# An eight-sequence attention stage: row maxima handed on in two halves, stacks turned by one-pass products

### What is the reference?

```python
q = rope(h @ Wq); k = rope(h @ Wk); v = h @ Wv            # h = layernorm(x)
scores = einsum("bhqd,bhkd->bhqk", q, k) / sqrt(8) + mask
scores = maximum(scores, finfo(float32).min)
attn = einsum("bhqk,bhkd->bhqd", softmax(scores), v)
a_scores = tanh(gate) * softmax(einsum("bhqd,bhkd->bhqk", q, a_k) / sqrt(8))
out = (attn + einsum("bhqk,bhkd->bhqd", a_scores, a_v)) @ Wo
```

### Which lines change?

- The maxima are handed on in two halves of 4 quads. Each has its own pair of small VectorE operations, turn, copy and one transfer (before 4). The first half of b+1 is turned in quad 5 of b, the second half in quad 1 of b+1 itself; its transfer stands in SyncE's queue behind the two weight chunks of b+1.
- Each quad makes one pair of untransposed scores (before: pairs 4 and 5 in quad 4, 6 and 7 in quad 5, none in quads 6 and 7).
- On VectorE the rotation goes behind pair 4 (before 5), and the subtraction that reads the adapter's keys behind pair 6 (before: behind all pairs and maxima).
- The two turns of the maxima become fills, so all fills are numbered in one list, which also alternates the banks. Fill n waits for the readers of fill n-2.
- The stacks are turned by a product of the type float32r with the rounded identity, instead of a float32 transpose.

```diff
-            MX = sc("row_max", [P, 4, 2, 2, QUADS // 2])
-            MXS = sc("max_split", [P, 4, 2, 2, QUADS])
-            MXT = sc("max_t", [P, TOK], F32R)
+            MX = sc("row_max", [P, 2, 2, QUADS // 2, 4])
+            MXS = sc("max_split", [P, 2, 2, 2 * QUADS // 2 * 4])
+            MXT = sc("max_t", [P // 2, TOK], F32R)
...
-            FX, FQK, FV, FA, FQT0, FQT1, FKT0, FAT0, FKT1, FAT1 = range(10)
-
-            PAIRS = ((0,), (1,), (2,), (3,), (4, 5), (6, 7), (), ())
+            FX, FQK, FV, FA, FQT0, FQT1, FKT0, FAT0, FKT1, FAT1, FO0, FO1, FM0, FM1 = range(14)
+
+            @classmethod
+            def fill_order(cls):
+                front = [cls.FX, cls.FQK, cls.FV, cls.FA, cls.FQT0, cls.FQT1, cls.FKT0, cls.FAT0]
+                order = [(f, 0) for f in front + [cls.FKT1, cls.FAT1]]
+                order += [(cls.FX, 1), (cls.FQK, 1), (cls.FV, 1), (cls.FM0, 0), (cls.FA, 1), (cls.FQT0, 1),
+                          (cls.FM1, 0), (cls.FQT1, 1), (cls.FKT0, 1), (cls.FAT0, 1)]
+                for b in range(NSEQ):
+                    if 0 < b + 1 < NSEQ:
+                        order += [(cls.FKT1, b + 1), (cls.FAT1, b + 1)]
+                    if b > 0:
+                        order += [(cls.FM1, b), (cls.FO0, b - 1), (cls.FO1, b - 1)]
+                    if b + 2 < NSEQ:
+                        order += [(f, b + 2) for f in front[:4]]
+                    if b + 1 < NSEQ:
+                        order += [(cls.FM0, b + 1)]
+                    if b + 2 < NSEQ:
+                        order += [(f, b + 2) for f in front[4:]]
+                return order + [(cls.FO0, NSEQ - 1), (cls.FO1, NSEQ - 1)]
...
+            def fill_ready(self, pe, f, b):
+
+                n = self.number[f, b]
+                if n > 1:
+                    pe.wait_ge(self.mread[n % 2], n // 2)
+                return ps[:, 6 + n % 2, :]
...
+                self.used_up(sp, self.FM0 + part, b)
+                sp.dma_start(QB[24:28, 4 * part:4 * part + 4, :, :].bitcast(F32),
+                             MXT[:].bitcast(F32)).then_inc(self.qb[part], 16)
...
                         sp.wait_ge(later_lo, 1 + 2 * b + slot)
                         sp.dma_start(w_raw[:, self.next_weights(b, slot)], w_ffn1[2 * b + slot]
                                      ).then_inc(in_raw[slot], 16)
+                    if b > 0:
+                        self.maxima_blocks_sync(sp, b, 1)
                     if blocks:
-                        for part in range(2):
-                            self.query_blocks_sync(sp, b + 1, 1 - par, part)
-                            self.maxima_blocks_sync(sp, b + 1, part)
+                        self.query_blocks_sync(sp, b + 1, 1 - par, 0)
+                        self.maxima_blocks_sync(sp, b + 1, 0)
+                        self.query_blocks_sync(sp, b + 1, 1 - par, 1)
...
-                    bank = self.fill_ready(pe, half, f)
+                    bank = self.fill_ready(pe, f, b)
                     for q in range(4):
                         g = g0 + q
-                        mm = pe.transpose(bank[:, q * P:(q + 1) * P],
-                                          stack[:, 4 * g:4 * g + 4, :].rearrange("p h d -> p (h d)"), ident[:])
+                        mm = pe.matmul(bank[:, q * P:(q + 1) * P],
+                                       stack[:, 4 * g:4 * g + 4, :].rearrange("p h d -> p (h d)").bitcast(F32R),
+                                       ident_r[:], start=True, stop=True)
                     mm.then_inc(self.mdone, 1)
...
-            def max_tensor(self, pe, b):
-                pe.wait_ge(self.maxed, b + 1)
-                pe.transpose(ps[:, 0, 0:P], MXS[:].rearrange("p t h w n -> p (t h w n)"), ident[:]
-                             ).then_inc(self.mxt, 1)
+            def max_tensor(self, pe, b, part):
+                pe.wait_ge(self.maxed, 2 * b + part + 1)
+                bank = self.fill_ready(pe, self.FM0 + part, b)
+                pe.transpose(bank[0:P // 2, 0:P], MXS[:, part].rearrange("p s n -> p (s n)"), ident[:]
+                             ).then_inc(self.mdone, 1)
...
-                    pe.wait_ge(self.qb[g // 4], 128 * (b + 1))
+                    pe.wait_ge(self.qb[g // 4], 80 * (b + 1))
...
-                        pairs = self.PAIRS[g] if maxima else ()
-                        for m in pairs[:1]:
-                            self.sq_tensor(pe, b + 1, 1 - par, m)
+                        if maxima:
+                            self.sq_tensor(pe, b + 1, 1 - par, g)
                         if g in (0, 1) and late:
                             self.turn_tensor(pe, b + 1, [self.FAT1 if g else self.FKT1])
+                        if g == 1 and out:
+                            self.max_tensor(pe, b, 1)
                         if g == 3 and out:
                             self.project_out_tensor(pe, b - 1)
                         if g == 3 and front:
@@ -1139,18 +1141,14 @@
                             self.project_v_tensor(pe, b + 2)
                         if g == 5 and front:
                             self.project_a_tensor(pe, b + 2)
-                        for m in pairs[1:]:
-                            self.sq_tensor(pe, b + 1, 1 - par, m)
+                        if g == 5 and maxima:
+                            self.max_tensor(pe, b + 1, 0)
                         if g == 6 and front:
-                            self.turn_tensor(pe, b + 2, [self.FQT0])
-                        if g == 6 and maxima:
-                            self.max_tensor(pe, b + 1)
-                        if g == 6 and front:
-                            self.turn_tensor(pe, b + 2, [self.FQT1])
+                            self.turn_tensor(pe, b + 2, [self.FQT0, self.FQT1])
                         if g == 7 and front:
                             self.turn_tensor(pe, b + 2, [self.FKT0, self.FAT0])
 
-                body(0, 0, False, False, True, True)
+                body(0, 0, True, False, True, True)
...
-            def max_scalar(self, act, b):
-                act.wait_ge(self.mxt, b + 1)
-                if b is not FIRST:
-                    for part in range(2):
-                        act.wait_ge(self.qb[part], 128 * b)
-                act.copy(MXT[:], ps[:, 0, 0:P]).then_inc(self.mxt_sb, 1)
+                    act.copy(dst, bank.rearrange(four, q=4)).then_inc(self.read(f, b), 1)
+
+            def max_scalar(self, act, b, part):
+                bank = self.filled(act, self.FM0 + part, b)
+                if part == 1:
+                    act.wait_ge(self.qb[0], 80 * (b + 1))
+                elif b is not FIRST:
+                    act.wait_ge(self.qb[1], 80 * b)
+                act.copy(MXT[:], bank[0:P // 2, 0:P]).then_inc(self.read(self.FM0 + part, b), 1)
...
                         if g == 5 and front:
                             self.project_a_scalar(act, b + 2)
+                        if g == 5 and maxima:
+                            self.max_scalar(act, b + 1, 0)
+                        if g == 5 and front:
                             self.stack_q_scalar(act, b + 2)
                             self.stack_k_scalar(act)
                         if g == 6 and front:
-                            self.turn_scalar(act, b + 2, par, [self.FQT0])
-                        if g == 6 and maxima:
-                            self.max_scalar(act, b + 1)
-                        if g == 6 and front:
-                            self.turn_scalar(act, b + 2, par, [self.FQT1])
+                            self.turn_scalar(act, b + 2, par, [self.FQT0, self.FQT1])
...
+            def max_vector(self, dve, b, part):
+
+                dve.wait_ge(self.sqread, 2 + 16 * b + 8 * (part + 1))
+                if b is not FIRST:
+                    self.filled(dve, self.FM0 + part, b - 1)
+                mx = MX[:, part].rearrange("p w g t -> p (w g t)")
+                dve.tensor_scalar(MXS[:, part, 0].bitcast(F32R), mx, LOWEST, -1.0, ALU.max, ALU.mult
+                                  ).then_inc(self.msteps, 1)
+                dve.wait_ge(self.msteps, 2 * b + part + 1)
+                dve.scalar_tensor_tensor(MXS[:, part, 1], mx, LOWEST, MXS[:, part, 0], ALU.max, ALU.add
+                                         ).then_inc(self.maxed, 1)
...
+                        if m == 3 and maxima:
+                            self.max_vector(dve, b + 1, 0)
                         if m == 3 and out:
                             self.residual_vector(dve, b - 1)
                         if m == 3 and front:
                             self.x_vector(dve, b + 2)
-                        if m == 5 and front:
+                        if m == 4 and front:
                             self.rope_vector(dve, b + 2)
+                        if m == 6 and front:
+                            self.adapter_keys_vector(dve, b + 2)
                     if maxima:
-                        self.max_vector(dve, b + 1)
-                    if front:
```

(116 more changed lines are left out.)

2 lines of the change are left out of this document (removed).

### What did one profiled run look like?

One profiled execution on the slowest core, in us unless ns is written; L12 is line 12 of the kernel. 1 busy time (PEld: TensorE's weight loads), 2 busy tenths in 40 slices (PEclk: granted clock), 3 DMA queues, 4 the chain that ended last, 5 costly groups with the idle time before them and its releaser, 6 DMA issues.

```text
span 760.7 us, 13924 instructions
## 1 busy us (share of the span) xinstructions
PE 662.8 (87%) x5384; PEld 532.6 (70%) x5384; DVE 441.1 (58%) x1427; ACT 312.2 (41%) x599; POOL 187.5 (25%) x224
## 2 busy tenths in 40 slices
PE   2766599999999856898999898899694999999998
PEld 1222399999999744566666666666463888888887
DVE  7999845555555435366576767656334454555453
ACT  2112044444444331465536364554252344444442
POOL 7565420000000032041413233231020222222212
PEclk9999689999999975699999999998696999999999
DMA  5343100000000000112021111112020000000000
GB/s 179 115 140 118 65 21 1 1 1 1 1 1 1 14 12 0 43 36 69 19 64 24 54 45 34 44 36 64 7 58 1 1 8 8 8 8 8 8 8 8
DMA packets 20833, 25.36 MB, mean 33 GB/s; under 512 B 2720, under 2 KB 16416, under 8 KB 20512
## 3 DMA queue, kind: packets, MB, share of 16 engines
q1 hardware_dynamic: 20768, 24.47, 11.1%
HBM read 19.75 MB, written 1.05 MB: 27 GB/s over the span
## 4 chain that ended last, share of the span: by engine, by line
PE 64%; DVE 24%; DMA 3%; ACT 2%; SPq 2%; issue 2%; POOL 1%; DVEq 0%; ACTq 0%; PEldq 0%
PE ps L83 16%; PE ps L85 15%; PE ps L84 15%; PE ps L1079 4%; PE ps L651 4%; PE ps L1060 3%; DVE ps L1340 3%; PE ps L1041 3%; DVE xn_then_rope L1360 3%; DVE w_lo L227 3%; DVE row_max L1337 3%; DVE mixed_t L377 2%; PE ps L1063 2%; DVE z L369 2%; SPq L916 2%; DMA q_blocks<-max_t 2%
## 5 line engine op out<-in xcount | busy, mean ns | idle before, releaser
L83 PE MATMUL ps<-w_hi,xt_hi 128*128 128x352 f32 (+4 forms) x368 | 133.6, 363 | 2.2 <-DVE xt_lo L484 1.9
L84 PE MATMUL ps<-w_lo,xt_hi 128*128 128x352 f32 (+4 forms) x368 | 127.9, 348 | 0.0
L85 PE MATMUL ps<-w_hi,xt_lo 128*128 128x352 f32 (+4 forms) x368 | 127.7, 347 | 0.0
L610 ACT ACTIVATE silu_gate<-ps 128x176 f32<-128x176 f32 (+1 forms) x168 | 56.6, 338 | 140.8 <-PE ps L85 140.5
L1337 DVE TENSOR_REDUCE row_max<-ps 128x2 f32<-128x256 f32 x128 | 53.4, 417 | 94.6 <-PE ps L1041 94.6
L1262 ACT ACTIVATE probs<-ps 128x1024 f32<-128x1024 f32 x64 | 65.6, 1024 | 59.5 <-PE ps L1063 59.4
L83 PE MATMUL ps<-w_hi,hidden_t_hi 128*128 128x256 f32 (+1 forms) x272 | 81.9, 301 | 0.0
L83 PEld LDWEIGHTS ps<-w_hi,xt_hi 128*128 128x128 f32 x368 | 71.5, 194 | 9.7 <-DVE xt_lo L484 2.7
L84 PE MATMUL ps<-w_lo,hidden_t_hi 128*128 128x256 f32 (+1 forms) x272 | 76.2, 280 | 0.0
L85 PE MATMUL ps<-w_hi,hidden_t_lo 128*128 128x256 f32 (+1 forms) x272 | 76.2, 280 | 0.0
L85 PEld LDWEIGHTS ps<-w_hi,xt_lo 128*128 128x128 f32 x368 | 71.5, 194 | 6.0
(11 more groups left out here) (170 smaller groups left out, 1377.6 us busy)
## 6 DMA issues: line engine op xcount, KB each, us to landing
w_raw<-in_w_ffn SPq DMA_DIRECT2D x32, 404.0 KB, 3.3
q_blocks<-q_t SPq DMA_DIRECT2D x64, 48.0 KB
toeplitz<-in_toep SPq DMA_DIRECT2D x16, 128.0 KB, 2.1
residual<-in_x SPq DMA_DIRECT2D x2, 512.0 KB, 4.6
ctx_t<-in_ctx_t SPq DMA_DIRECT2D x1, 1024.0 KB, 7.3
wa_raw<-in_w_attn SPq DMA_DIRECT2D x1, 1024.0 KB, 4.9
q_blocks<-max_t SPq DMA_DIRECT2D x64, 8.0 KB
out<-residual SPq DMA_DIRECT2D x8, 128.0 KB, 1.7
```

The source lines that it names most:

```text
L83: pe.matmul(out, hi, w_hi, start=first, stop=False)
L84: pe.matmul(out, hi, w_lo, start=False, stop=False)
L85: return pe.matmul(out, lo, w_hi, start=False, stop=last)
L610: act.activation(self.silu_of(u), self.parts(u)[0], ACT.Silu).then_inc(self.silu, 1)
```

### What were the times without the change?

| | before |
|---|---|
| median of 3 runs, us | 762.27 (759.84 to 762.65) |
| profiled execution: time / span, us | 762.52 / 760.7 |
| whole span: PE / DVE / ACT / POOL busy | 87% / 58% / 41% / 25% |
| attention, about | 300 to 580 us |
| one inner sequence (406.84 to 441.00) | 34.16 us |
| in it: PE / DVE / ACT / POOL busy, us | 30.91 / 22.75 / 17.86 / 9.72 |
| in it: mean granted clock of TensorE | 0.95 of full |
| from 420 to 428 us: granted clock | 0.79 of full |
| four turns of a stack (L1022): products / weight loads, us | 0.66 / 0.42 |

### Did it help?

Slower: a run takes 7.5% more time than it did.

The changed kernel takes 818.88 us (median; before 761.68 us in the same comparison): ratio 1.0751, 95% interval 1.0692 to 1.0811. The profiled execution took 817.02 us (before 762.52 us), with a span of 815.2 us.

The account below looks back on a forecast made before the run. TensorE was taken to bound the attention, so removed waits return only idle time. Five inner sequences lose 14 us, the start gains 3.5 and the last two sequences about 1: 762 + 9.5, near 771.5 us; likeliest 771, range 758 to 783.

Parts of the forecast that it names:

- the transfer behind the second weight chunk: Before quad 4: the second half's transfer, 1.92 us long, lands near 428.5; about 2 us idle, in seven sequences.
- the bank shared with the adapter's keys: First turn of the queries waits for VectorE's reader behind pair 6: about 2.1 us idle, in six sequences.
- The price of 0.5 us for VectorE's last pair: Sequence boundary: VectorE's pair 7 runs into the next sequence, delaying it by up to 1 us; 0.5 in the sum.
- the clock only as a possible gain: Other side: clock's drop to 0.79 vanishes, inner sequence loses 2 us, time 747; faster by over 0.5% given 0.14.
- the 9.5 us of the sum: Whole kernel: net loss added to 762, after the gains at the start and in the last two sequences.
- forecast to pay 2.8 us: Each inner sequence: pays 2 + 2.1 + 0.5 and gains 1.8, so 2.8 us more.
- the start gain 3.5 us: Start of the kernel: gains 3.5 us, since nothing waits for all maxima there.
- the last two sequences 1 us: End of the kernel: the last two sequences gain about 1 us together.
- 14: Five inner sequences at 2.8 us more each: 14 us lost.
- The gain of 1.8 us per inner sequence: Boundary wait for the maxima's transfers, 0.78 us idle, goes; 1 us more for the single turn's wait and the rotation.
- Little from the one-pass turns: Turns of the stacks, 4.2 us in a sequence: little expected of making them one-pass.

### Why was the prediction wrong?

The main cause of the loss of 57 us is two waits of TensorE that the new order places in a sequence, together with the lower clock that they bring when both are there. With the maxima's transfer alone moved ahead of the second weight chunk the kernel took 761.87 us, with the bank's reader alone moved ahead of pair 6 it took 777.03 us, and with both 742.80 us, against 818.88 us with neither. The two gains, 57.0 and 41.9 us, add to 98.9, while both together give 76.1: the waits share 23 us. The profiles show that what they share is the clock. TensorE's idle time over the span fell by 23.1 and 9.4 us with the single edits and by 35.6 with both, nearly their sum. Its busy time, with nearly the same instructions, fell by 30.7 and 30.6 us with the single edits and by 34.0 with both: taking away either wait gave almost the whole of it back (693.1 us in the changed kernel; 662.4, 662.5 and 659.1 in the others; 662.8 before).

- **The direction and both places were right.** The prediction named the transfer behind the second weight chunk and the bank shared with the adapter's keys as the new waits. The second was sized well: 2.1 us predicted, 2.19 measured. The price of 0.5 us for VectorE's last pair, which runs into the next sequence, did not show: TensorE has no idle time at the boundary.
- **The clock was left out of the sum: the step that failed.** The prediction priced every wait by its idle time, and named the clock only as a possible gain. The span grew by 24.2 us of idle TensorE and by 30.3 us of longer busy time. The idle time alone, against the 9.5 us of the sum, would have brought 786 us, an estimate from 762 + 24.2 and just above the range; the rest of the way to 819 is the clock. An inner sequence was forecast to pay 2.8 us and paid 9.5 (43.7 against 34.15): 4.6 us more idle and 4.9 us more busy, at a mean clock of 0.79 instead of 0.95. In the sequence shown above the clock stood at half behind the bank wait for 12.8 us of full work.
- **The transfer was sized too small: a second, smaller error.** The prediction took 1.92 us for it, the row of the last of four transfers. One transfer of all four parts took 3.96 us, as long as the four did together (4.04 us from the first issue to TensorE's start). TensorE's wait was 3.1 us in an inner sequence, not 2, and 4.8 and 6.2 us in the last two.
- **The edges were forecast as a gain and were a loss.** The prediction spoke of the transfer's wait in seven sequences and the bank's in six, but its sum charged them in the five inner ones alone, let the start gain 3.5 us and the last two sequences 1 us. The first score product of sequence 1 came 3.8 us later than before (346.69 against 342.85 us), and the last two sequences took 3.2 us more. The five inner ones paid 47.7 us instead of 14.
- **The gain of 1.8 us per inner sequence did not come.** With both waits gone, an inner sequence takes 34.2 us, as before: 0.5 us less idle, 0.5 us more busy at a clock of 0.90 instead of 0.95. The idle time at the boundary (0.78 us) and the one behind the rotation (0.55 us) did go, and TensorE's wait for VectorE's pair is 1.60 instead of 1.77 us; but a wait of 1.04 us came that the prediction did not name: the first product for the sequence after next stands until VectorE has read the output projection out of its bank, and that read now comes behind the small operations of the first maxima. No run takes this wait away. What the halves gain is at the edges, above all 12.1 us in the last sequence but one, where before TensorE stood for VectorE's pairs and then for the transfers, at a mean clock of 0.73. The changed kernel has 4.8 of these 12.1 us as well (33.3 us instead of 38.1), and loses 8 us in the last one, of which the wait for the transfer is 6.2.
- **"Little from the one-pass turns" was right for their pace and wrong for their price.** Eight turns take 1.08 us at full clock (466.95 us on), and the product that follows starts 0.92 us after the first of them; two groups of four took 0.66 us each before. But in the changed kernel they cost 24 us: with float32 transposes put back it took 794.69 us. Put alone into the kernel before they cost 0.72% (766.90 us), and with both waits gone nothing (742.80 against 742.36 us). So they cost little by themselves, and much where both waits are there. Why is not settled: with one-pass turns and both waits the clock stayed at half for 0 to 17 us behind the bank wait, with float32 transposes for 3.4 us each time, and with one-pass turns and the bank wait alone for 3.4 us or less in sequences 1 to 5. What the clock does behind a wait therefore hangs on more than the wait and the turns next to it.
- **The Trainium skill**, TensorE: Matmul & The Clock Gate, section Part 1 (the HAM clock gate), says that an idle TensorE falls to half rate and that sustained work brings the full rate back. The trace agrees in part. In the changed kernel the clock fell close to the end of the bank wait in five of its six sequences, and in the sixth not at all. The full rate came back each time, but behind up to 17 us of unbroken work.
- **Why their pace is the same.** The same page, section LDWEIGHTS, gives the time to load weights by their columns; for 128 columns that is 107 ns, an estimate from its formula. By that the load and not the product would set the pace of a turn. The trace agrees at full clock: float32 and one-pass turns, and the one-pass products of 128 columns in the output projection (424.23 and 424.34 us before), all start 0.11 us apart. At half clock they start 0.21 us apart (from 420.97 us in the changed kernel), which the formula as it stands does not give.

### What carries over to other kernels?

Before a transfer with a consumer close behind it is put into an engine's queue, look at what the entry ahead of it waits for: here a weight chunk with time to spare held up the maxima. When fills of a shared bank are numbered anew or their readers moved, check each fill n against the place of the reader of n-2 in its engine's order. Do not price new waits of 2 to 3 us of a busy TensorE by their idle time alone, nor one by one: here either wait alone left TensorE busy about 3 us longer than neither did, and both together 34 us. Read the granted clock behind each wait in several sequences, not in one.

### What was not expected of the hardware?

- The clock stayed at half for 12.8 us while TensorE had no idle time at all (103 products, busy 12.80 of 12.80 us). In the same place it came back after 3.4 us with another kind of turn, and after 3.4 us or without any fall in sequences 1 to 5 with the same turns and the transfer moved ahead.
- The periods of the inner sequences were very even in four kernels: 34.1 to 34.2 us before and with both waits gone, 37.4 to 37.7 with the reader alone earlier, 40.9 to 41.2 with the transposes back in the changed kernel. In the changed kernel they ran from 39.0 to 47.3, with 44.4 and 44.5 in two. With both waits gone 0.5 us less idle time did not shorten the period of 34.15 us: TensorE was busy 0.5 us longer, at a lower clock.
- One transfer of 32 KB into four partitions took 3.96 us, four of 8 KB issued one behind another 4.04 us. The Trainium skill, DMA: Bandwidth & Descriptors, section Rules for kernel authors, advises joining small transfers into a large one; in time to landing nothing was gained here, only time of the issuing queue (0.62 us instead of 2.70 us). It also says that a slowest dimension of less than 16 keeps a transfer to at most as many engines, which would be four here; no run tells whether this is the reason.
